# Ternary weight scales made inside the expert loop, two y banks, and a new order of four queues

**Trace summary.** How to read it: one execution, slowest core, us unless ns; L and a number is a source line. 1 busy time by engine, 2 the same in 40 slices (tenths; PEclk the granted TensorE clock), 3 DMA queues, 4 the chain that set the end, 5 groups by cost and what they waited for, 6 DMA issues and landing times.

```text
span 393.2 us, 10623 instructions
## 1 busy us (share of the span) xinstructions
PE 314.0 (80%) x3149; PEld 244.7 (62%) x3150; DVE 282.7 (72%) x627; ACT 234.0 (60%) x498; POOL 125.9 (32%) x167
## 2 busy tenths in 40 slices
PE   4896643999999999899998999918987765755683
PEld 3464133988889988798988998904543422422572
DVE  2599972666856777557866656651579999999987
ACT  2544501578735765547755545635878999696382
POOL 7140012255555555546546545330000002711000
PEclk9997765899999999999999999966999989897597
DMA  6985295345533345232232232125000000021006
GB/s 194 398 311 228 101 262 218 113 106 145 148 55 57 88 116 147 45 65 41 42 54 41 42 55 41 28 35 206 1 2 0 0 0 2 0 83 54 0 2 213
DMA packets 28792, 36.74 MB, mean 93 GB/s; under 512 B 7974, under 2 KB 24550, under 8 KB 28518
## 3 DMA queue, kind: packets, MB, share of 16 engines
q1 hardware_dynamic: 21782, 26.55, 19.9%
q0 software_dynamic: 6992, 9.97, 13.6%
HBM read 24.25 MB, written 10.95 MB: 90 GB/s over the span
## 4 chain that ended last, share of the span: by engine, by line
PE 52%; DVE 25%; issue 8%; ACT 7%; DMA 5%; DVEq 1%; SPq 1%; POOL 0%; POOLq 0%; ACTq 0%
PE ps L1591 20%; PE ps L1573 20%; DVE early L1347 3%; DVE peak L1331 3%; PE ps L1646 2%; DMA early<-h_rows,row_now 2%; DVE w_area L1086 2%; PE ps L1548 2%; DVE early L1321 2%; DMA x_rows<-early,row_of_result 2%; DVE x_sb L1354 1%; PE ps L1625 1%; PE ps L1440 1%; DVE h_tok L1103 1%; DVE h_cut L1164 1%
## 5 line engine op out<-in xcount | busy, mean ns | idle before, releaser
L810 ACT ACTIVATE early<-ps,b_now 128x128 f32<-128x128 f32 x256 | 79.9, 363 | 70.1 <-PE ps L1573 65.9
L1573 PE MATMUL ps<-early,w_area 128*128 128x128 f16 x1536 | 93.5, 222 | 5.7 <-issue 4.1
L1573 PEld LDWEIGHTS ps<-early,w_area 128*128 128x128 f16 x1536 | 89.1, 99 | 10.6 <-issue 8.1
L1591 PE MATMUL ps<-w_area,early 128*128 128x256 f16 x768 | 90.3, 273 | 1.1 <-issue 0.7
L1591 PEld LDWEIGHTS ps<-w_area,early 128*128 128x128 f16 x768 | 71.5, 98 | 13.1 <-DVE early L1249 1.7
L653 POOL DMA_INDIRECT x_rows<-early,row_of_result x32 | 51.5, 1610 | 59.8 <-issue 33.1
L1249 DVE TENSOR_TENSOR early<-early 128x256 f16<-128x256 f32 x128 | 54.6, 427 | 4.4
L1247 DVE CAST early<-early 128x256 f16<-128x256 f32 x128 | 39.6, 309 | 23.9 <-ACT early L810 23.7
L1646 PE MATMUL ps<-h_tok,w1qT 128*128 128x512 f16 x128 | 34.5, 421 | 12.4 <-DVE wdec L1323 5.8
L1258 DVE SCALAR_TENSOR_TENSOR early<-ps,weight_now,peak 128x256 f32<-128x256 f32 x32 | 15.5, 484 | 36.6 <-PE ps L1591 36.6
L636 POOL DMA_INDIRECT early<-h_rows,row_now x32 | 32.5, 1016 | 25.1 <-POOL row_now L633 25.1
(11 more groups left out here) (232 smaller groups left out, 470.0 us busy)
## 6 DMA issues: line engine op xcount, KB each, us to landing
w_area<-in_L_ffn_W_dram SPq DMA_DIRECT2D x8, 1024.0 KB, 5.7
wdec<-in_L_cond_W_dec_dram SPq DMA_DIRECT2D x1, 3855.0 KB, 17.1
x_sb<-in_x_dram SPq DMA_DIRECT2D x4, 512.0 KB, 5.1
x_rows<-x_sb SPq DMA_DIRECT2D x1, 2048.0 KB, 6.3
h_rows<-h_cut SPq DMA_DIRECT2D x4, 512.0 KB, 4.0
wdec<-in_L_ffn_w_dram SPq DMA_DIRECT2D x2, 1024.0 KB, 7.7
x_sb<-x_rows SPq DMA_DIRECT2D x8, 256.0 KB, 5.2
out_dram<-x_sb SPq DMA_DIRECT2D x8, 256.0 KB, 2.2
```

What stands on the lines that cost most here:

```text
L810: ins = act.activation(g32[v][:, f * P:(f + 1) * P], hidden(f), ACT.Gelu, bias=b1_now[:, u, f:f + 1], scale=1.0 / W_SCALE)
L1573: ins = pe.matmul(dst, w[u][:, c * F + f * P:c * F + (f + 1) * P], xgT[v][:, (part_x * DC + c) * P:(part_x * DC + c + 1) * P], start=(m == ...
L1591: ins = pe.matmul(ps[:, 4 + v, 0:D], g[v][:, f * P:(f + 1) * P], w[u][:, WN + f * D:WN + (f + 1) * D], start=(f == 0 and m == 0), stop=(f ...
```

**Starting point.**

| what | us |
|---|---|
| time, median of 3 runs (395.63 to 397.0) | 397.0 |
| the profiled execution's own time | 394.93 |
| its span | 393.2 |
| adapter and router, 0 to 100 us | 100 |
| expert loop, 100 to 257 us: PE busy 151.45 | 157 |
| 257 to 292 us: PE busy 22.80, DVE 17.32, ACT 22.88 | 35 |
| 292 to 340 us: PE busy 33.91, DVE 45.99, ACT 42.75 | 48 |
| 340 us to the end: PE busy 33.09, DVE 47.11, ACT 32.54 | 53.2 |
| one raise of the peak on VectorE: median of 14 | 1.22 |

**Reference program.**

```python
# layer 0: an adapter conditioned on cond_512, then a top-2 mixture of 8 experts (256 -> 1024 -> 256)
x = x + _L0_ffn_ref(_L0_cond_ref(x, cond_512, ...), Wg, W1, b1, W2, b2)

# layer 1: a low-rank conditioned projection (rank K = 30), then a BitNet feed-forward
U = (mu @ W_dec + b_dec).reshape(B, 257, 30)
param = einsum('bik,kj->bij', U, V)
y = einsum('bsd,bde->bse', x, param[:, :-1]) + param[:, -1]

def act_quant(x):
    scale = 127.0 / clip(max(abs(x), -1), 1e-05)
    return clip(round(x * scale), -128, 127) / scale
def weight_quant(w):
    scale = 1.0 / clip(mean(abs(w)), 1e-05)          # one scale for a whole matrix
    return clip(round(w * scale), -1, 1) / scale     # ternary
def bit_linear(x, w):
    return einsum('bsd,hd->bsh', act_quant(x), weight_quant(w))

h = bit_linear(y, w1)                                # 256 -> 1024
h = depthwise_conv1d(h, conv_w, conv_b)              # three taps along the tokens
h = silu(h)
x = x + bit_linear(h, w2)                            # 1024 -> 256
```

**Patch.** The sums of magnitudes go from SBUF to a row in DRAM and from there back to all partitions, by two DMAs in the second and third turn of the loop over expert pairs. VectorE adds them up and makes the scales at the head of the last pair. After the loop ScalarE rounds w1 without waiting for VectorE, and loads the silu table behind it; VectorE clips w1 before it turns to w2. All four turns and evacuations of the ternary weights stand ahead of the first front step. Front steps 1 and 3 project into a second bank. The orders of the queues of PE, ACT and DVE are new throughout, the scale row is made and used by halves, and the two units of GpSimd stand beside other work of VectorE. Blank lines and parts of the new ACT order are left out.

```diff
+    w_abs_row = nc.dram_tensor("w_abs_row", [1, 2 * P], F32, kind="Internal").ap()
...
+        w_abs_all = wdec[:, 0:2 * P]
...
+        def y_bank(s):
+            return 3 if s in (1, 3) else 7
+        def y_turns_before(s):
+            return s if s > 4 else s - 1
         ON_POOL = (9, 11)
         HALF_ON_ACT = (5, 6, 7)
-        SILU_ORDER = [0, 1, 2, 4, 3, 5, 6, 7, 8, 12, 10, 13, 9, 11, 14, 15]
+        SILU_ORDER = [0, 2, 1, 3, 4, 5, 6, 7, 8, 9, 11, 14, 13, 10, 12, 15]
...
             with sp.Fori(0, E // 2) as pair:
+                with sp.If(pair == 1):
+                    sp.wait_ge(w_abs_summed, 2)
+                    sp.dma_start(w_abs_row.rearrange("o (p m) -> (o p) m", m=2), w_abs[:, :]).then_inc(w_abs_out, 16)
+                with sp.If(pair == 2):
+                    sp.wait_ge(w_abs_out, 16)
+                    sp.dma_start(w_abs_all, w_abs_row.to_broadcast([P, 2 * P])).then_inc(w_abs_all_in, 16)
...
-            act.activation(silu_once[:, :], silu_once[:, :], ACT.Silu)
             act.wait_ge(w_scales_done, 1)
             act.activation(bit_raw[:, 0:WN], bit_raw[:, 0:WN], ACT.Identity, bias=round_col[:, 0:1], scale=w_inv[:, 0:1]).then_inc(w1_rounded, 1)
+            act.activation(silu_once[:, :], silu_once[:, :], ACT.Silu)
             act.wait_ge(w1_clipped, 1)
             act.activation(tern[:, 0:WN], bit_raw[:, 0:WN], ACT.Identity, bias=unround_col[:, 0:1]).then_inc(ternary_done[0], 1)
...
-                    ins = act.activation(rounded[:, s % 2, t, :], ps[:, 7, t * D:(t + 1) * D], ACT.Identity,
+                    ins = act.activation(rounded[:, s % 2, t, :], ps[:, y_bank(s), t * D:(t + 1) * D], ACT.Identity,
...
-            def evac_scale(b):
+            def evac_scale(b, n):
                 if b > 0:
                     act.wait_ge(chunk_int8, b * HC)
-                for n in range(S // BLK):
-                    act.wait_ge(scale_row_made, b * (S // BLK) + n + 1)
-                    act.activation(scale_row[:, n * BLK:(n + 1) * BLK], ps[:, 4 * (1 - b) + 1 + 2 * n, :], ACT.Copy).then_inc(scale_row_done, 1)
+                act.wait_ge(scale_row_made, b * (S // BLK) + n + 1)
+                act.activation(scale_row[:, n * BLK:(n + 1) * BLK], ps[:, 4 * (1 - b) + 1 + 2 * n, :], ACT.Copy).then_inc(scale_row_done, 1)
...
+            for n in range(4):
+                evac_w(n)
             evac_x2(0)
             evac_x2(1)
             evac_z(0)
+            evac_z(1)
             evac_x2(2)
-            evac_w(0)
-            evac_z(1)
             to_integers(0)
-            evac_w(1)
+            evac_x2(3)
             evac_z(2)
-            evac_x2(3)
             to_integers(1)
             evac_x2(4)
             evac_z(3)
-            evac_w(2)
+            evac_xq(0)
+            to_integers(2)
             evac_x2(5)
-            to_integers(2)
+            to_integers(3)
+            evac_xq(1)
             evac_z(4)
-            evac_xq(0)
-            evac_xq(1)
-            to_integers(3)
-            evac_w(3)
             evac_xq(2)
-            evac_z(5)
             evac_xq(3)
             to_integers(4)
+            middle_tap(0)
...
             to_half(0, 5)
-            evac_scale(1)
             to_half(0, 6)
+            evac_scale(1, 0)
             to_half(0, 7)
+            evac_scale(1, 1)
             for f in range(0, 8):
                 to_half(1, f)
...
+            def weight_scales():
+                dve.wait_ge(w_abs_all_in, 16)
+                link(dve.tensor_reduce(w_mean[:, :], w_abs_all.rearrange("p (q m) -> p m q", m=2), AX.X, ALU.add))
+                link(dve.tensor_scalar(w_mean[:, :], w_mean[:, :], 1.0 / (HF * D), MIN_ABS, ALU.mult, ALU.max))
+                link(dve.reciprocal(w_inv[:, :], w_mean[:, :]))
+                link(dve.reciprocal(w_step[:, :], w_inv[:, :]))
+                dve.wait_ge(small_in, 16 * 5)
+                dve.tensor_scalar(conv_scaled[:, :, :], conv_taps[:, :, :], w_step[:, 0:1], None, ALU.mult).then_inc(w_scales_done, 1)
             with dve.Fori(0, E // 2) as pair:
+                with dve.If(pair == E // 2 - 1):
+                    weight_scales()
...
-            dve.wait_ge(w_abs_total, 1)
-            link(dve.tensor_scalar(w_mean[:, :], ps[:, 0, 0:2], 1.0 / (HF * D), MIN_ABS, ALU.mult, ALU.max))
-            link(dve.reciprocal(w_inv[:, :], w_mean[:, :]))
-            link(dve.reciprocal(w_step[:, :], w_inv[:, :]))
-            dve.wait_ge(small_in, 16 * 5)
-            dve.tensor_scalar(conv_scaled[:, :, :], conv_taps[:, :, :], w_step[:, 0:1], None, ALU.mult).then_inc(w_scales_done, 1)
+            dve.wait_ge(w1_rounded, 1)
+            dve.tensor_scalar(bit_raw[:, 0:WN], bit_raw[:, 0:WN], ROUND - 1.0, ROUND + 1.0, ALU.max, ALU.min).then_inc(w1_clipped, 1)
             tern = h_cut[:, :, :].rearrange("p a b -> p (a b)")
             r = bit_raw[:, WN:2 * WN]
             link(dve.tensor_scalar(r, r, w_inv[:, 1:2], ROUND, ALU.mult, ALU.add))
             link(dve.tensor_scalar(r, r, ROUND - 1.0, ROUND + 1.0, ALU.max, ALU.min))
             dve.wait_ge(w_abs_summed, 2)
             dve.tensor_scalar(tern[:, WN:2 * WN], r, ROUND, None, ALU.subtract).then_inc(ternary_done[1], 1)
-            dve.wait_ge(w1_rounded, 1)
-            dve.tensor_scalar(bit_raw[:, 0:WN], bit_raw[:, 0:WN], ROUND - 1.0, ROUND + 1.0, ALU.max, ALU.min).then_inc(w1_clipped, 1)
             def scales(s):
                 two = slice(PAIR * s, PAIR * (s + 1))
                 dve.wait_ge(y_summed, s + 1)
-                link(dve.tensor_reduce(amax[:, two], ps[:, 7, :].rearrange("p (t d) -> p t d", t=PAIR), AX.X, ALU.max,
+                link(dve.tensor_reduce(amax[:, two], ps[:, y_bank(s), :].rearrange("p (t d) -> p t d", t=PAIR), AX.X, ALU.max,
                                        apply_absolute_value=True))
                 link(dve.tensor_scalar(qstep[:, two], amax[:, two], MIN_ABS, 1.0 / MAXQ, ALU.max, ALU.mult))
                 dve.reciprocal(qscale[:, two], qstep[:, two]).then_inc(token_scales_done, 1)
...
                 dve.wait_ge(scale_row_done, (b + 1) * (S // BLK))
                 dve.tensor_tensor(q8[b][:, f, :], gact[b][:, f, :], scale_row[:, :], ALU.mult).then_inc(chunk_int8, 1)
+            def quantise2_by_halves(b, f):
+                for n in range(S // BLK):
+                    dve.wait_ge(scale_row_done, b * (S // BLK) + n + 1)
+                    half = slice(n * BLK, (n + 1) * BLK)
+                    for c in (f, f + 1):
+                        ins = dve.tensor_tensor(q8[b][:, c, half], gact[b][:, c, half], scale_row[:, half], ALU.mult)
+                        if n == S // BLK - 1:
+                            ins.then_inc(chunk_int8, 1)
             def finish(b, k):
                 dve.wait_ge(output_summed, b * TB // 2 + k + 1)
...
             scales(0)
             scales(1)
             quantise(0)
+            quantise(1)
             scales(2)
-            quantise(1)
             scales(3)
             quantise(2)
             quantise(3)
             scales(4)
             quantise(4)
+            convolve(0)
+            convolve(1)
             scales(5)
-            convolve(0)
+            convolve(2)
+            convolve(3)
             quantise(5)
-            convolve(1)
-            convolve(2)
             scales(6)
-            convolve(3)
             convolve(4)
+            raise_peak(2)
+            raise_peak(1)
             quantise(6)
             convolve(5)
             scales(7)
-            raise_peak(1)
+            raise_peak(3)
             quantise(7)
-            raise_peak(2)
             convolve(6)
+            convolve(7)
             raise_peak(4)
-            convolve(7)
-            raise_peak(3)
+            raise_peak(5)
             convolve(8)
-            for n in range(5, 8):
-                raise_peak(n)
+            raise_peak(6)
+            raise_peak(7)
             convolve(10)
             token_scales(0)
             convolve(12)
+            convolve(13)
             quantise2(0, 0)
+            convolve(14)
             quantise2(0, 1)
-            convolve(13)
             quantise2(0, 2)
-            convolve(14)
+            raise_peak(9)
+            raise_peak(11)
+            quantise2(0, 3)
+            raise_peak(14)
+            quantise2(0, 4)
+            raise_peak(13)
+            convolve(15)
+            raise_peak(10)
             raise_peak(12)
-            raise_peak(10)
-            quantise2(0, 3)
-            raise_peak(13)
-            raise_peak(9)
-            quantise2(0, 4)
-            convolve(15)
-            raise_peak(11)
-            raise_peak(14)
             raise_peak(15)
             quantise2(0, 5)
+            quantise2(0, 6)
             token_scales(1)
-            quantise2(0, 6)
             quantise2(0, 7)
-            for f in range(0, 7):
+            quantise2_by_halves(1, 0)
+            for f in range(2, 8):
                 quantise2(1, f)
-            finish(0, 0)
```

(152 more changed lines are left out.)

**Effect.** New time over old: 0.9956, so close to no change.

| kernel | time, median us | ratio to before | 95% interval |
|---|---|---|---|
| before | 395.63 | | |
| after | 393.98 | 0.9956 | 0.9937 to 0.9974 |

The change gains 1.65 us (395.63 - 393.98) where 5.9 were forecast. The profiled execution of the kernel after took 393.82 us with a span of 392.1. In the later measurements one execution of 783.35 us of the kernel before and one of 416.38 us with the old order of units are left out of the ratios, and the second also out of the median of that kernel.

What follows compares the result with a forecast made beforehand. After the expert loop no engine was the limit at first; from the first convolution VectorE's queue sets the end. Gains of 2.5 + 1.7 + 1 + 1 - 0.3 = 5.9 us gave 391.1 us, range 386.5 to 395.3.

Steps and rivals of the forecast that it cites:

- With the scales at hand ScalarE rounds w1 while VectorE is still leaving the loop: Tail of the expert loop: ternary weights complete about 2.5 us sooner, little of that a gain by itself.
- The first token step some 1 us later: Front, before the first unit: the weights' four evacuations now stand ahead of this step, so it begins about 1 us later.
- The first unit 2.5 us sooner through the second y bank and the freed queues: End of the front: first unit near 289 us instead of 291.71, as two projections need not wait for each other's rounding.
- The collisions of VectorE with GpSimd, 2.7 us: VectorE work slowed beside GpSimd: 1.7 us gained on one raise of the peak, 1 us on a tiny scaling.
- The scale row by halves, 1 us: At the end: VectorE idled 2.01 us for the scale row; having it by halves gains 1 us.
- The loop, 0.3 us for scales and branches: Expert loop: the scales and branches put into it cost perhaps 0.3 us.
- The strongest way to the other side: First token step delayed and a reordered queue waiting 3 to 4 us among the units: 399 us; chance of slower 0.08.

**Why the prediction was right in its direction and wrong in its size.**

The forecast was 391.1 us, 5.9 less than the 397.0 before; the change gains 1.65 us (393.98 against 395.63, ratio 0.9956, interval 0.9937 to 0.9974). The time lies in the forecast range of 386.5 to 395.3 us, but 1.37 us of the way there is the kernel before itself, whose median came out at 395.63 over more runs: that much is luck.

The main cause of the missing gain is the front of the BitNet stage, the time from the last result of the expert loop to the first unit. It was to get 2.5 us shorter and got 1.58 longer: 36.97 us, where it was 35.39. Two parts of the change make that, and each was put right alone. With the sums of magnitudes read back from DRAM within the turns of the loop that have work, and the scales made one turn sooner, the kernel took 391.94 us and its tail, from the last result of the loop to the end, 134.94 us instead of 136.93. With the ternary weights turned and copied out between the front steps again it took 392.65 us, with a tail of 135.16 us. With both the tail was 133.59 us and the first unit came at 33.77.

The main cause of the gain that is left is the new order of the queues behind the first unit. With the new front and the old order there (the whole scale row with it) the kernel was 0.28% slower than the kernel before (interval 0.02 to 0.54%); the new order turns that into 0.44% faster.

- **"With the scales at hand ScalarE rounds w1 while VectorE is still leaving the loop", so that the weights are complete 2.5 us sooner.** This step failed. The loop over pairs has four turns, but with this input only four experts have tokens, and they fill the first two. What the change puts into the third and fourth turn runs behind the work. The read from DRAM is issued 1.38 us behind the last result and takes 2.86 us on the chain of waits; ScalarE idles 7.38 us until the scales come, 5.57 us behind the last result (4.83 before). The weights are complete 12.67 us behind it (11.80 before). The number of loads in the profile, eight of 1,024 KB, told before the change how many experts are in use.
- **The first token step some 1 us later, since four evacuations stand ahead of it.** The direction was right, the size was not: ScalarE begins that step 16.39 us behind the last result, 4.5 us later than before, as the weights did not come sooner and the evacuations take 3.9 us.
- **The first unit 2.5 us sooner through the second y bank and the freed queues.** From a start 1 us late that meant 3.5 us regained. They regain 3.0 us, but from a start that is 4.5 us late, and so the first unit is 1.58 us late. Without the second bank, in the same order, the kernel took 401.31 us: the order depends on the bank.
- **The collisions of VectorE with GpSimd, 2.7 us: 1.7 for a raise of the peak and 1 for a small scaling.** The collisions are gone, and they were larger than counted. The raise (2.98 us against 1.22), the step of the scales (1.03 against 0.17, overlooked) and the small scaling (1.92 against 0.18) were 4.36 us too long together, and from the first unit on VectorE is busy 89.00 us instead of 93.10. But VectorE waits 1.97 and 1.64 us for taps of ScalarE in that place now, where it waited 0.31 and 0.54 us for ScalarE before, and from the first unit to the end of the last raise the two profiles differ by 1.07 us only. The Trainium skill (GPSIMD Engine Reference, section Key points) says that GpSimd shares its SBUF interfaces with VectorE and contends with VectorE's instructions that have two SBUF inputs or run in a 2-port perf mode. The traces agree as to the inputs: beside GpSimd the raise, with two inputs in SBUF, took 2.98 us against 1.22, and the taps, with one input in PSUM, 1.27 to 1.28 as ever. The two small steps read one tensor each and were held too; no run here shows in which mode they ran.
- **The scale row by halves, 1 us.** From the last raise to the end it is 25.73 us before and 25.27 after: 0.46 us, and that holds the other reorderings of this stretch too. The first half comes sooner, VectorE waits 0.47 us for the second, and four halves take 2.58 us where two whole chunks took 2.36.
- **The loop, 0.3 us for scales and branches.** The scales were not made beside the loop's work at all, and no cost of the branches was isolated.

By the first profile of each kernel these terms cancel: -1.58 + 1.07 + 0.46 = -0.05 us, and the tails are 136.88 and 136.93 us. What remains for the measured 1.65 us is a second thing that the prediction did not see. The order of the units before is unsteady. From the first unit to the end the kernel before took 101.49 us in one profile and 105.99 in another, and 103.42 us with the old order of units behind the new front; with the new order it was 99.35 to 100.45 us in five profiles of five kernels. In the two long ones TensorE's granted clock fell among the first units, to 0.51 over 10 us and to 0.55 to 0.59 over 4 us; in the short one it was 1.00 there. Timed side by side, nine executions of the kernel before lie 2.53 us apart and nine of the kernel after 1.64. That the timed median is a mixture of such executions fits (1.65 lies between the 0 and the 3.5 us that the two tails of before would give) but is argued from few profiles, not shown; how often the kernel before meets the low clock stays open. In none of the five profiles with the new order did the clock fall in the first 20 us of the units, so it is open too whether this order avoids the fall or would bear it better.

The strongest way to the other side was named as a delay of the first token step together with a new stall of 3 to 4 us among the units. The delay came, greater than thought. The stall came in part, as VectorE's two waits of 1.97 and 1.64 us for taps, but the collisions that went away in the same place outweigh it.

**What to carry to other kernels.**

Work that is put into a late turn of a loop is hidden only if that turn has work: count the turns that the input really fills (loads or results in the profile), and place the issue and the wait in those. When a reordering moves work ahead of a stage to clear it, look whether that engine would otherwise wait within the stage; if it does, the work was free there. And where two profiles of one kernel differ in the same stretch by more than the effect that is sought, one profile before is not enough: take the stretch from a mark inside the program, and from several executions.

**What the runs showed that was not expected.**

The granted clock of TensorE at the first units differed between two executions of the same program, 1.00 and 0.51 over some 10 us, that is 2.4 against 1.2 GHz for about all of that stretch. Ahead of the fall the engine did the same short transposes and projections in both, busy 8.14 and 7.92 us of 10. The first unit of eight matmuls took 3.03 us where it took 1.89, two projections 2.07 and 1.91 us where they took 1.13 and 1.05, and the tail took 3.5 us more. The Trainium skill (TensorE: Matmul & The Clock Gate, section What's actually happening) says that the throttled state is the default and that activity releases the throttle. The traces agree behind the loop, where TensorE has idled 7.58 us: there eight transposes of the weights took 1.03 us at a granted clock of 0.50, and eight later ones 0.62 at 1.00. At the first units they do not: the engine was busy for all of the 10 us at 0.51. What makes the clock fall at the first units in one execution and not in the other is not shown.

The loop's last result came between 254.27 and 257.21 us in eight profiles, without regard to the kernel, so nearly 3 us of spread lie ahead of the changed part.
